# LayerNorm, low-rank attention and gated FFN on eight cores: the opening reordered, with the weight fold ahead of x and a ScalarE square root

### What is the reference?

```python
xn = _layernorm(x)                      # x: (2, 2048, 512), mean and variance over 512
# _L0_attn_ref(xn, Wq, Wk, Wv, Wo): RANK 64, 16 heads, v split by heads
qf = hidden_states @ Wq.T
kf = hidden_states @ Wk.T
head_f = jnp.ones((NUM_HEADS, RANK), hidden_states.dtype)
scores = jnp.einsum('hr,bir,bjr->bhij', head_f, qf, kf)   # the same for every head
attn = softmax(scores)
out = (attn @ (hidden_states @ Wv.T)) @ Wo.T
# _L0_ffn_ref(xn, w_gate, w_up, w_down): 512 -> 2048 -> 512
gated = jax.nn.silu(gate) * up
ffn = jnp.einsum('bsh,dh->bsd', gated, w_down)
x = x + out * _silu(ffn)
```

### Which lines change?

- x is loaded behind three fold blocks instead of two, and TensorE runs the three parts of blocks 0 to 2 in order, then nine small matmuls (`keep_warm`), then block 3's first part.
- ScalarE makes the high parts of Wo, VectorE those of Wv (blocks 0 to 2) and all the fold remainders; GpSimd makes none.
- The own tokens' deviation is a ScalarE square root, a VectorE reciprocal and one correction step, in place of a bit-pattern guess and two correction steps.
- The sum of the key weights is reduced on VectorE first and then by one small matmul beside the first gate; its users follow in chunk 0.
- The second chunk's gate and up weights are split ahead of chunk 0's Silu; a Silu on one column stands ahead of them.
- The fold is copied out and stored during the FFN (places (0, DOWN) and (1, GATE)), its buffer lies over the fold's own, and the second transposed block of the other tokens is queued by SyncE without a wait. Splits of that block, and the own queries and keys, move one or two places later.

```diff
@@ -42,11 +42,10 @@
 WV, WO = range(2)
 NEWTON_STEPS = 3
-WARM_UP = 9
+WARM_UP = 10
+KEEP_WARM = 9
 GATE, UP, DOWN = range(3)
-POOL_SPLITS = ((0, WO), (1, WO), (1, WV), (2, WO), (2, WV), (3, WO))
-DVE_SPLITS = ((0, WV), (3, WV))
@@ -59,17 +58,19 @@
         BESIDE[places[n // each]].append((stage, i))
-put("stats", range(TT, TILES), (0, GATE), (0, UP), (2, UP), (2, DOWN), (3, DOWN), (4, GATE))
-put("load_x", [2], (0, DOWN))
+put("stats", range(TT, TILES), (0, GATE), (0, DOWN), (2, UP), (2, DOWN), (3, DOWN), (4, GATE))
 put("load_x", [3], (2, UP))
-put("split_x", range(KD), (0, UP), (0, DOWN))
-put("split_x", range(KD, 2 * KD), (1, UP), (1, DOWN))
+put("split_x", range(KD), (0, DOWN), (1, GATE))
+put("own", [0], (1, UP))
+put("split_x", range(KD, 2 * KD), (1, DOWN), (2, GATE))
 put("split_x", range(2 * KD, 3 * KD), (3, GATE), (3, UP))
+put("sum_wk", [0], (0, GATE))
+put("centre_wk", [0], (0, DOWN))
+put("store_fold", range(KD), (0, DOWN), (1, GATE))
 put("guess", [1], (4, UP))
 put("keys", [1], (2, GATE))
 put("keys", [2], (3, GATE))
 put("keys", [3], (4, GATE))
-put("own", [0], (1, GATE))
 put("scores", range(TILES), (5, GATE), (5, UP), (5, DOWN), (6, GATE), (6, UP), (6, DOWN), (7, GATE), (7, UP))
 put("turn_max", [0], (7, DOWN))
@@ -119,10 +120,10 @@
         before = ExitStack()
-        fold_whole, fold_lo, fold_hi = split_in_place("fold", [P, KD, 2, DIM], before)
         fold_place = ExitStack()
         fold_out = sb("fold_out", [P, KD, DIM], F32, fold_place)
         fold_place.close()
+        fold_whole, fold_lo, fold_hi = split_in_place("fold", [P, KD, 2, DIM], before)
         xr_whole, xr_lo, xr_hi = zip(*[split_in_place(f"xr{u}", [P, KD, N], before) for u in range(2)])
         before.close()
@@ -262,11 +266,11 @@
             sp.dma_start(fold_whole[:, 0, WO], wvo[0, :, WO]).then_inc(wvo_loaded[0], 16)
             sp.dma_start(fold_whole[:, 0, WV], wvo[0, :, WV]).then_inc(wv_first_loaded, 16)
-            load_wvo(1)
+            for j in range(1, KD - 1):
+                load_wvo(j)
             for t in range(TT):
                 sp.dma_start(xn_whole[:, t, :], x[t]).then_inc(x_loaded[t], 16)
-            load_wvo(2)
-            load_wvo(3)
+            load_wvo(KD - 1)
             load_gu(0)
             sp.dma_start(wqk_whole[:], wqk).then_inc(wqk_loaded, 16)
@@ -274,13 +278,15 @@
             load_x(1)
             sp.dma_start(xr_whole[1][:], xt[0]).then_inc(xr_loaded[1], 16)
             load_down(1)
-
-            sp.wait_ge(fold_copied, KD)
-            sp.dma_start(fold_dram, fold_out[:]).then_inc(fold_stored, 16)
+            sp.dma_start(xr_whole[0][:], xt[1]).then_inc(xr_loaded[0], 16)
+
             for c in range(2, HC):
                 load_gu(c)
                 if c < BLOCKS:
                     load_x(c)
+                if c == 2:
+                    sp.wait_ge(fold_copied, KD)
+                    sp.dma_start(fold_dram, fold_out[:]).then_inc(fold_stored, 16)
                 load_down(c)
@@ -294,15 +300,11 @@
         @block.gpsimd
         def _(pool):
             nc.gpsimd.memset(ones_square[:], 1.0).then_inc(const_ready, 1)
+            nc.gpsimd.memset(eps_col[:], EPS).then_inc(const_ready, 1)
             nc.gpsimd.memset(ident[:], 0.0).then_inc(const_ready, 1)
-            pool.wait_ge(const_ready, 2)
+            pool.wait_ge(const_ready, 3)
             nc.gpsimd.affine_select(out=ident[:], in_=ident[:], compare_op=ALU.not_equal, fill=1.0, base=0,
                                     pattern=[[-1, P]], channel_multiplier=1).then_inc(const_ready, 1)
-
-            for j, w in POOL_SPLITS:
-                pool.wait_ge(wvo_hi, j + 1)
-                nc.gpsimd.tensor_tensor(fold_lo[:, j, w], fold_whole[:, j, w], fold_hi[:, j, w].bitcast(F32),
-                                        ALU.subtract).then_inc(wvo_lo_pool, 1)
             links = [0]
@@ -337,17 +339,12 @@
             def fold_part(j, i):
-                a, b = SPLIT[-i if j == 0 else i]
+                a, b = SPLIT[-i]
                 if i == 0:
-                    pe.wait_ge(wvo_hi, j + 1)
-                    if j == 0:
-                        pe.wait_ge(wv_first_hi, 1)
+                    pe.wait_ge(wo_hi_ready, j + 1)
+                    pe.wait_ge(wv_hi_ready, j + 1)
                 else:
-                    part = (j, WO if b == LO else WV)
-                    if part in POOL_SPLITS:
-                        pe.wait_ge(wvo_lo_pool, POOL_SPLITS.index(part) + 1)
-                    else:
-                        pe.wait_ge(wvo_lo, DVE_SPLITS.index(part) + 1)
+                    pe.wait_ge(wvo_lo, 2 * j + i)
                 for k in range(KD):
                     last = mm(ps[:, k, :], fold[a][:, j, WV, k * P:(k + 1) * P], fold[b][:, j, WO, :],
@@ -364,13 +361,10 @@
                                                xn_whole[:, t, k * P:(k + 1) * P], ident[:])
                 last.then_inc(xt_done, 1)
-            def sum_wk():
-
-                pe.wait_ge(wqk_loaded, 16)
-                for k in range(KD):
-                    last = mm(ps[:, B_GATE, 0:RANK], ones_square[:], wqk_whole[:, k, RANK:P], start=(k == 0),
-                              stop=(k == KD - 1))
-                last.then_inc(wk_summed, 1)
+            def sum_wk(_):
+
+                pe.wait_ge(wk_added, 1)
+                mm(ps[:, B_SIDE + 1, 0:RANK], ones_square[:], wk_sum[:], start=True, stop=True).then_inc(wk_summed, 1)
             def make_keys(n):
@@ -389,6 +383,7 @@
             def make_own(_):
                 pe.wait_ge(wqk_lo_ready, 1)
+                pe.wait_ge(wk_ready, 1)
                 for k in range(KD):
                     last = triple(ps[:, B_SIDE, :], lambda a: wqk_s[a][:, k, :], lambda b: xt_own[:, b, k, :],
@@ -468,30 +463,30 @@
                         one_beside(at, t)
+            def keep_warm(times):
+                for _ in range(times):
+                    mm(ps[:, B_SIDE, 0:P], ones_square[:], ones_square[:], start=True, stop=True)
+
             pe.wait_ge(const_ready, 1)
-            for _ in range(WARM_UP):
-                mm(ps[:, B_SIDE, 0:P], ones_square[:], ones_square[:], start=True, stop=True)
-            pe.wait_ge(const_ready, 3)
-
-            for j in range(KD - 2):
+            keep_warm(WARM_UP)
+            pe.wait_ge(const_ready, 4)
+
+            for j in range(KD - 1):
                 for i in range(3):
                     fold_part(j, i)
-            fold_part(KD - 2, 0)
+            keep_warm(KEEP_WARM)
             fold_part(KD - 1, 0)
-            fold_part(KD - 2, 1)
-            sum_wk()
-            fold_part(KD - 2, 2)
             for k in range(KD - 1):
                 turn(k)
...
             turn(KD - 1)
             fold_part(KD - 1, 2)
-            pe.wait_ge(wk_ready, 1)
-            for c in range(HC):
+            gate(0)
+            up(0)
+            for c in range(1, HC):
                 gate(c)
                 up(c)
-                if c:
-                    down(c - 1, (c, DOWN))
+                down(c - 1, (c, DOWN))
@@ -567,10 +562,7 @@
             def load_x(n):
-                if n == 2:
-                    act.wait_ge(fold_stored, 16)
-                else:
-                    act.wait_ge(keys_done, n - 2)
+                act.wait_ge(keys_done, n - 2)
                 act.dma_start(xr_whole[n % 2][:], xt[n - 1]).then_inc(xr_loaded[n % 2], 16)
@@ -593,6 +585,8 @@
                 copy(keys[0:RANK, 0:N], ps[RANK:P, B_SIDE, :]).then_inc(own_hi, 1)
             def scores(j):
+                if j == 0:
+                    act.wait_ge(fold_stored, 16)
                 act.wait_ge(s_done, j + 1)
                 if j < TT:
@@ -618,37 +612,49 @@
                 act.wait_ge(xn_ready, j + 1)
                 copy(xn_hi[:, j, :], xn_whole[:, j, :]).then_inc(xn_hi_ready, 1)
-            stages = {"load_x": load_x, "split_x": split_x, "keys": make_keys, "own": make_own, "scores": scores,
+            def centre_wk(_):
+                act.wait_ge(wk_ready, 1)
+                copy(wkk[:, :, 0:RANK], wk_centred[:]).then_inc(wkk_ready, 1)
+
+            def store_fold(k):
+                act.wait_ge(fold_done, k + 1)
+                copy(fold_out[:, k, :], ps[:, k, :]).then_inc(fold_copied, 1)
+
+            stages = {"load_x": load_x, "split_x": split_x, "centre_wk": centre_wk, "store_fold": store_fold,
+                      "keys": make_keys, "own": make_own, "scores": scores,
                       "spread_max": spread_max, "exp": exponentials, "split_p": split_p, "split_xn": split_xn}
-            def split_wvo(j):
+            act.wait_ge(const_ready, 2)
+            nc.scalar.activation(std[:, 0:1], ones_square[:, 0:1], ACT.Sqrt, bias=eps_col[:, 0:1]).then_inc(std_ready, 1)
+            act.wait_ge(std_ready, 1)
+            for j in range(KD - 1):
                 act.wait_ge(wvo_loaded[j], 16)
-                copy(fold_hi[:, j], fold_whole[:, j]).then_inc(wvo_hi, 1)
-
-            act.wait_ge(wvo_loaded[0], 16)
```

(134 more changed lines are left out.)

### Where does the old version spend its time?

The page is one execution under the profiler, slowest core; times in us unless marked ns, Lnnn a source line. Parts: engine busy times, 40 slices in busy tenths (PEclk is TensorE's granted clock), DMA queues, the critical chain, the costliest instruction groups (busy, mean ns, idle before and its releaser), DMA issues.

```text
span 237.0 us, 3415 instructions; the slowest of 8 cores (233.8 to 237.0 us)
## 1 busy us (share of the span) xinstructions
PE 225.1 (95%) x1006; PEld 184.6 (78%) x1006; DVE 155.5 (66%) x274; ACT 113.5 (48%) x196; POOL 11.8 (5%) x25
## 2 busy tenths in 40 slices
PE   7697999989999999999999999899999999999994
PEld 6576788767888878888888888678888888888884
DVE  0678887469787577775778854699920799902245
ACT  2243646365734747553353539647314999402100
POOL 1561000000002200000000000000000000000000
PEclk9799999999999999999999999999999999999999
DMA  5999469869141332404134325403100910000013
GB/s 137 280 311 358 186 213 318 159 182 243 57 133 48 89 95 39 119 17 131 44 92 133 65 76 127 129 7 137 44 0 8 297 52 0 1 3 0 0 44 133
DMA packets 9617, 26.68 MB, mean 113 GB/s; under 512 B 896, under 2 KB 1152, under 8 KB 8960
## 3 DMA queue, kind: packets, MB, share of 16 engines
q1 hardware_dynamic: 9312, 24.38, 35.8%
q10 hardware_dynamic: 288, 2.10, 2.7%
HBM read 24.38 MB, written 2.10 MB: 112 GB/s over the span
## 4 chain that ended last, share of the span: by engine, by line
PE 64%; DMA 12%; DVE 10%; ACT 5%; issue 5%; SPq 1%; DVEq 0%; ACTq 0%
PE ps L335 40%; PE ps L499 18%; DMA gu_whole<-wgu 4%; DMA xr_whole<-xt 4%; DMA xn_whole<-x 4%; PE ps L403 2%; PE ps L385 2%; DVE gated_whole L844 1%; DVE gu_lo L681 1%; DVE xr_lo L681 1%; DVE down_lo L681 1%; ACT gu_hi L554 1%; DVE xn_whole L735 1%; ACT p_whole L611 1%; DVE stats L702 1%
## 5 line engine op out<-in xcount | busy, mean ns | idle before, releaser
L335 PE MATMUL ps<-xt_own,gu_hi 128*128 128x512 f32 x256 | 79.2, 391 | 2.2 <-DVE gu_lo L681 1.2
L335 PEld LDWEIGHTS ps<-xt_own,gu_hi 128*128 128x128 f32 x256 | 47.7, 188 | 13.2 <-issue 3.4
L335 PE MATMUL ps<-xt_own,gu_lo 128*128 128x512 f32 x128 | 49.8, 389 | 0.0
L681 DVE TENSOR_TENSOR gu_lo<-gu_whole,gu_hi 128x512 fp32r<-128x512 f32 x32 | 21.7, 687 | 12.3 <-ACT gu_hi L554 12.3
L554 ACT ACTIVATE gated_hi<-gated_whole 128x512 fp32r<-128x512 f32 x16 | 10.1, 633 | 40.5 <-DVE gated_whole L844 40.5
L335 PEld LDWEIGHTS ps<-xt_own,gu_lo 128*128 128x128 f32 x128 | 24.0, 188 | 5.1
L335 PE MATMUL ps<-down_hi,gated_hi 128*128 128x512 f32 x64 | 25.2, 393 | 0.8 <-DVE gated_lo L681 0.8
L554 ACT ACTIVATE gu_hi<-gu_whole 128x512 fp32r<-128x512 f32 x32 | 19.0, 624 | 12.7 <-DMA gu_whole<-wgu 12.7
L499 PE MATMUL ps<-p_hi,xn_hi 128*128 128x512 f32 x64 | 25.0, 391 | 0.0
L335 PE MATMUL ps<-down_lo,gated_hi 128*128 128x512 f32 x64 | 24.9, 390 | 0.0
L499 PE MATMUL ps<-p_hi,xn_lo 128*128 128x512 f32 x64 | 24.9, 389 | 0.0
(11 more groups left out here) (109 smaller groups left out, 329.9 us busy)
## 6 DMA issues: line engine op xcount, KB each, us to landing
gu_whole<-wgu SPq DMA_DIRECT2D x16, 512.0 KB, 5.2
down_whole<-wdown SPq DMA_DIRECT2D x16, 256.0 KB, 2.8
xn_whole<-x SPq DMA_DIRECT2D x3, 1024.0 KB, 9.2
xr_whole<-xt ACTq DMA_DIRECT2D x2, 1024.0 KB, 7.1
fold_whole<-wvo SPq DMA_DIRECT2D x3, 512.0 KB, 9.3
xn_whole<-x SPq DMA_DIRECT2D x4, 256.0 KB, 7.8
xr_whole<-xt SPq DMA_DIRECT2D x1, 1024.0 KB, 16.3
fold_scratch<-fold_out SPq DMA_DIRECT2D x1, 1024.0 KB, 4.1
```

What stands on the lines that cost most here:

```text
L335: ins = mm(dst, stat(a), mov(b), start=(first and i == 0), stop=(last and i == 2))
L681: return nc.vector.tensor_tensor(dst, whole, first.bitcast(F32), ALU.subtract)
```

### How long did it take before?

| | |
|---|---|
| time before | 239.82 us, median of 3 (239.67 to 254.73) |
| profiled execution | 239.06 us, span 237.0 us (slowest core, number 6; the eight from 233.8 to 237.0) |
| busy | PE 225.1 us (95%), PEld 184.6, DVE 155.5, ACT 113.5, POOL 11.8 |
| chain that ended last | PE 64%, DMA 12%, DVE 10%, ACT 5%, issue 5% |

### What did the forecast say?

A chain of x's blocks, VectorE's statistics, 1/deviation and normalizing, then TensorE's turns was taken to bound the opening, up to the first gate matmuls at 25.88 us. Sum: 239.8 - 2.5 - 1.2 + 0.2 = 236.3 us, range 234.5 to 238.6 us.

### What happened to the run time?

New time over old: 0.9825, so faster.

The changed kernel takes 235.34 us (median) against 239.75 us for the kernel before on the same chip: ratio 0.9825, 95% interval 0.9805 to 0.9844. On another chip the same kernel gave 0.9829 (0.9785 to 0.9874). The profiled execution took 235.34 us, its slowest core (number 0) 233.6 us, the eight cores 231.7 to 233.6 us.

The account below looks back on a forecast made before the run.

Parts of the forecast that it names:

- Step 1: Opening, between statistics and normalizing: three VectorE operations take about 1.2 us instead of 0.17 us exactly while GpSimd runs fold splits.
- Step 2: Opening: normalizations end at 19.1 us against 21.67 us, so the first gate starts 2.5 us earlier, near 23.4 us.
- what follows keeps its length: Between normalizing and the first gate: turns, last fold block and copies take as long as before; gate near 23.4 us.
- Step 3: Ahead of the turns: TensorE idles longer and its granted clock falls, costing about 6 us and ending near 242 us.
- Step 4: Behind the first gate: 1.2 us of 1.65 us of TensorE waits around the other tokens' blocks is taken back.
- the three old waits: TensorE waits of 1.02, 0.39 and 0.24 us around the second and third block of the other tokens.
- the late transfer: Other tokens' second and third block: transfer started late behind the fold's store; queued early, it helps take back 1.2 us.

### Why was the prediction right, and which of its steps were not?

The prediction gave 236.3 us, range 234.5 to 238.6 us, 79% for within 2%; measured were 235.34 us, ratio 0.9825 (0.9805 to 0.9844). It took 2.5 us from an earlier first gate, 1.2 us from waits in the first FFN chunks, and gave 0.2 us back. Time and direction held; two of the three terms did not have these sizes, and in part the time was met by luck. The time fell by 4.4 us where 3.5 us were forecast. The mean span of the eight cores fell by 2.8 us over all runs (235.5 to 232.7 us); for the rest the slowest core came nearer to the mean (1.8 and 2.2 us over it in two sets of executions before, 1.0 and 1.5 us in two sets after) and the time outside the slowest core's span fell from 2.1 to 1.7 us. None of this second part was foreseen.

**The main cause is the earlier start of the first gate matmul, measured at 1.9 us on the mean of eight cores (25.47 to 23.53 us) of a mean span that fell by 2.6 us.** It takes two things together, VectorE's tiles early and TensorE's own work out of the way. Means of eight cores, us:

| | normalizing starts | first gate starts |
|---|---|---|
| the kernel before | 19.23 | 25.47 |
| before, without GpSimd's three late subtractions | 16.64 | 25.09 |
| changed, with the old way to 1/deviation | 18.70 | 25.00 |
| changed | 16.96 | 23.53 |

Early tiles in the old kernel bring 0.4 us, the changed kernel with late tiles 0.5 us, both together 1.9 us. In these two single cases the clock also fell, on two and on three of the eight cores, between 16 and 24 us. With the square root alone undone the mean span rose by 1.9 us and the time to 237.87 us. The other two undone pieces left the mean start of the gate where it was: with the nine small matmuls left out it was 23.55 us, though the mean span rose by 1.2 us, to a time of 237.09 us (ratio to the kernel before 0.9908, 0.9878 to 0.9937); with fold block 2 behind x it was 23.47 us, the mean span rose by 0.7 us and the time to 236.57 us, which is not clear of the changed kernel's 235.34 and 235.39 us. In both, the profiled execution has the loss in later waits. Which part of TensorE's new order counts, the key sum of 0.8 us that left the opening or the high parts that VectorE now makes, is open.

**Step 1, VectorE's small steps waited for GpSimd's subtractions: right as to the mechanism.** In the kernel before, up to three steps of four columns each took 1.12 to 1.29 us while GpSimd subtracted 128x512 tiles at 1.26 us each; with those three subtractions left out they took 0.16 to 0.17 us on every core. The Trainium skill, page "SBUF — State Buffer", section "Who interferes with whom", says that a VectorE instruction with two SBUF inputs contends with a GpSimd instruction that reads SBUF, that tensor_scalar can contend too where it runs in a 2-port mode, and that whoever is second blocks for the other's whole instruction. With that rule the traces agree: a step of 0.17 us became one of about the length of a GpSimd operation.

**Step 2, that this was worth its full length at the gate: wrong.** The prediction moved the whole chain behind normalizing forward by one amount and took "what follows keeps its length". Its VectorE side came out nearly as forecast: normalizing starts at 17.87 us on the slowest core and at 16.58 to 17.05 us on the others, where the working had 17.2 us (its four statistics of 0.6 us from 12.9 us end at 15.3 us, not at the 15.5 us that it gives; measured were 15.99 us). What it left out is that TensorE can come last. The kernel before without the three subtractions shows it: normalizing 2.6 us earlier brought only 0.8 us of mean span and a ratio of 0.9981 (0.9957 to 1.0004). In the kernel before, TensorE had idled only 0 to 1.32 us ahead of the turns, 0.79 us on the mean; the rest of the delay it had filled with its own work. On a core of the run without the subtractions it ran from 16.51 to 24.27 us with fold, key sum and turns and hardly a wait. In the changed kernel five cores still wait 0.27 to 0.50 us for the tiles, and their gates start 2.5 us earlier on the mean, as forecast. On the other three TensorE comes last, and theirs start 1.0 us earlier. So the 2.5 us came out as 1.9 us on the mean, and as 1.3 us from slowest core to slowest core (25.88 to 24.60 us).

**Step 3, the risk of a falling clock: real, but at another place.** The prediction named a fall of the clock while TensorE idles ahead of the turns. In the changed kernel no core shows it. Without the nine small matmuls four of eight cores fell between 16 and 24 us; with the slower 1/deviation, and waits of 2.17 to 2.43 us ahead of the turns, three of eight fell, to a granted clock of 0.57 to 0.66 between 20 and 24 us, and started the gate at 25.55 to 26.05 us where the others had 23.98 to 24.83 us. One of these others had waited 2.43 us as well, and its clock stayed at 1.00, so that the length of the wait alone does not tell which core falls. The quick root brings the tiles 1.7 us earlier on the mean and also shortens these waits, to at most 0.81 us in two profiled executions. The Trainium skill, page "TensorE: Matmul & The Clock Gate", section "HAM oscillation — how this bites in real kernels", tells of a matmul kernel whose waits between bursts of matmuls bring the half rate back at the next burst; the trace with the slower 1/deviation shows such a case, with turns of 2.38 us instead of 1.47 us behind the wait. A fall between 8 and 12 us was there before and after. Before, it cost little, as x's chain was longer (gates at 24.98, 25.52 and 25.88 us with it, up to 25.92 us without). After, TensorE is what these cores wait for: their gates start at 24.60 and 24.72 us in place of about 23.0 us, and one of them is the slowest of the eight. There the nine matmuls lie on the path: they ran from 17.62 to 19.79 us, and block 3's first part waited for them.

**Step 4, 1.2 us of FFN waits taken back: wrong.** From the first gate to that of the fourth chunk the eight cores took 28.16 us on the mean before and 28.05 us after; the three old waits (1.16 us on the mean, 1.65 us on the slowest core) gave way to one of 1.15 to 1.18 us on every core. The wait for the late transfer is gone, as forecast; for the work that moved one place later the prediction had counted no cost. Moving four splits one place earlier again shrank the new wait to at most 0.29 us, put one of 0.35 to 0.54 us ahead of a down product, and left the 28.05 us as they were. What sets the length is the chain of ScalarE and VectorE to the fourth chunk's gate weights: with the splits in either place VectorE's sum of the first keys starts 24.45 us behind the first gate and the subtraction that the fourth gate needs 27.1 us behind it. From slowest core to slowest core the stretch gave 0.6 us (28.66 to 28.04 us).

**What made up for it, not foreseen: late waits.** The slowest core before had 1.42 us of TensorE waits, at 150 and 156 us; the slowest core after had none there, and 0.34 us at 85 us. About 12 us ahead of the first of them ScalarE had waited for gate/up weights, 2.29 us before and 0.54 us after. In the timeline of ScalarE, the slowest core before and the slowest core after:

```profile
138.53 1.15 ACT L554 ACTIVATE gu_hi<-gu_whole 128x512 fp32r<-128x512 f32 x2 [2.29 <-DMA gu_whole<-wgu]
```

```profile
135.12 1.16 ACT L549 ACTIVATE gu_hi<-gu_whole 128x512 fp32r<-128x512 f32 x2 [0.54 <-DMA gu_whole<-wgu]
```

On the mean of the cores these waits fell by 0.4 us. They differ from core to core of one execution (0 to 1.99 us), so it is not shown that the change caused their fall, nor that ScalarE's wait caused TensorE's. From slowest to slowest the account is 1.3 + 0.6 + 1.1 us of the 3.4 us by which the span fell.

### What carries over to other kernels?

Before a wait on one engine is put down as gain, read how long the engine that waits had been idle (here 0 to 1.32 us, where the tiles were 2.6 us late) and what work of its own it has done meanwhile; a faster producer is worth only that much until the consumer's queue is shortened too. Where the time is that of the slowest of eight cores, compare all cores, stage by stage: one core's timeline gave 1.3 us for a step that was worth 1.9 us on the mean. And measure the length of a stretch, not the waits listed in it: a wait of 1.17 us was removed and the stretch stayed at 28.05 us. What has to be shortened is the chain that feeds the waiting instruction.

### What did the runs show of the hardware that was not expected?

- The granted clock of the kernel before fell on some cores in every execution: on the mean 4.3 or 4.4 of the eight cores had a clock of 0.994 or less over the span, against 1.3 and 0.3 for the changed kernel and 3.8 without the nine small matmuls. Leaving out these matmuls of no use (2.17 us of them) made the mean span 1.2 us longer, although the mean gate did not move and the cores whose clock had fallen early reached the gate 1.5 us sooner.
- A core can run its matmuls at half pace while its row shows a granted clock of 1.00: in the second profiled execution of the changed kernel, fold parts came 1.85 and 1.71 us apart from 7.92 us on, where 0.91 us is full pace (gate at 26.10 us); in the first, one of the three late cores shows the same from 7.47 us on, 1.84 us apart (gate at 24.05 us).
